# Masked decays split over two buffers on GpSimd, and the state's mask applied by ScalarE: a scan kernel on eight cores

**Profile.** How to read it: one execution, slowest core, us unless ns; L and a number is a source line. 1 busy time by engine, 2 the same in 40 slices (tenths; PEclk the granted TensorE clock), 3 DMA queues, 4 the chain that set the end, 5 groups by cost and what they waited for, 6 DMA issues and landing times.

```text
span 837.3 us, 17216 instructions; the slowest of 8 cores (835.6 to 837.3 us)
## 1 busy us (share of the span) xinstructions
PE 746.1 (89%) x6768; PEld 617.5 (74%) x6768; DVE 721.4 (86%) x1167; ACT 603.7 (72%) x1215; POOL 218.1 (26%) x213
## 2 busy tenths in 40 slices
PE   0399598999999999999999999999989995899995
PEld 0254486778788777877787887788777785799995
DVE  4789499999999999999999999999994643499996
ACT  0264569797977888797878888797877851588884
POOL 2004632112112221211122321112122100155655
PEclk9999798999999999999999999999999996899998
DMA  8800000000000000000000000000000001011111
GB/s 254 267 1 1 0 1 2 2 20 2 20 2 20 12 11 20 1 20 2 20 2 21 20 2 20 2 20 2 21 3 18 21 1 41 11 58 57 58 58 67
DMA packets 17776, 24.67 MB, mean 29 GB/s; under 512 B 2816, under 2 KB 14240, under 8 KB 17312
## 3 DMA queue, kind: packets, MB, share of 16 engines
q1 hardware_dynamic: 17696, 23.57, 8.8%
HBM read 17.28 MB, written 6.29 MB: 28 GB/s over the span
## 4 chain that ended last, share of the span: by engine, by line
PE 73%; ACT 12%; issue 5%; DVE 5%; DMA 2%; POOL 1%; SPq 1%; DVEq 0%; POOLq 0%; ACTq 0%
PE proj L571 13%; PE proj L523 9%; PE proj L560 8%; PE turned L805 5%; PE y_sums L680 5%; PE y_sums L690 4%; PE ring L725 3%; PE ring L815 3%; PE y_sums L815 3%; PE turned L705 3%; PE turned L579 2%; ACT y_affine L845 2%; PE proj L510 2%; PE y_sums L673 2%; ACT x_d L845 2%
## 5 line engine op out<-in xcount | busy, mean ns | idle before, releaser
L1146 DVE SCALAR_TENSOR_TENSOR conv_out<-conv_in,w_conv,conv_out 128x512 f32<-128x512 f32 x336 | 260.8, 833 | 6.0 <-ACT conv_out L845 6.0
L428 POOL TENSOR_TENSOR ln_rs<-ln_vm,minus_half 128x1 f32<-128x1 f32 x32 | 17.6, 551 | 450.9 <-DVE ln_vm L1374 450.9
L571 PE MATMUL proj<-gate,w_out 128*128 128x256 f32 x540 | 121.8, 380 | 1.0 <-DVE xb L1202 0.7
L571 PEld LDWEIGHTS proj<-gate,w_out 128*128 128x128 f32 x540 | 101.2, 190 | 15.5 <-issue 2.1
L845 ACT ACT_TABLE_LOAD x66 | 84.7, 1283 | 2.5 <-PEq L1482 1.3
L845 ACT ACTIVATE y_affine<-turned,chan 128x128 f32<-128x128 f32 x192 | 70.2, 462 | 1.4 <-PE turned L579 1.4
L845 ACT ACTIVATE gate<-proj 128x512 f32<-128x512 f32 x48 | 28.3, 589 | 59.4 <-PE proj L560 59.1
L845 ACT ACTIVATE state_diag<-state 32x512 f32<-32x512 f32 x96 | 59.8, 623 | 1.3 <-DVE state L1342 0.6
L845 ACT ACTIVATE x_d<-conv_out,d_chan 128x128 f32<-128x128 f32 x192 | 59.3, 393 | 0.0
L560 PE MATMUL proj<-xz_hi,w_z_hi 128*128 128x256 f32 x288 | 53.1, 293 | 4.3 <-issue 4.3
L680 PE MATMUL y_sums<-state_diag,cs 96*64 96x384 f32 x256 | 48.4, 499 | 8.7 <-ACT state_diag L845 8.7
(11 more groups left out here) (178 smaller groups left out, 1721.8 us busy)
## 6 DMA issues: line engine op xcount, KB each, us to landing
xb<-in_x SPq DMA_DIRECT2D x8, 768.0 KB, 13.1
xres<-in_x SPq DMA_DIRECT2D x16, 384.0 KB, 3.6
out<-gate SPq DMA_DIRECT2D x32, 192.0 KB, 1.9
gate<-in_w_xbc SPq DMA_DIRECT2D x1, 1152.0 KB, 9.7
conv_out<-in_w_z SPq DMA_DIRECT2D x1, 1152.0 KB, 10.0
w_out<-in_w_out SPq DMA_DIRECT2D x1, 1152.0 KB, 11.7
xres<-in_band_c SPq DMA_DIRECT2D x1, 220.5 KB, 2.9
mix<-in_to_group SPq DMA_DIRECT2D x2, 48.0 KB, 8.0
```

What stands on the lines that cost most here:

```text
L571: mm = e.matmul(proj[1][:, n * HALF:(n + 1) * HALF], w_out[:, k, m * P:(m + 1) * P], gate[:, h, k], start=(k == 0), stop=(k == ZC - 1))
L1146: e.scalar_tensor_tensor(out=acc, in0=conv_in[:, c, dy:ROWS + dy, dx:dx + W], scalar=w_conv[:, c, tap:tap + 1], in1=acc, op0=ALU.mult, op1 ...
```

**Timings so far.**

| | before |
|---|---|
| median of 3 runs | 839.73 us |
| profiled execution, its own time | 839.13 us |
| span of its slowest core (core 2) | 837.3 us (cores 835.6 to 837.3) |
| mean granted clock of that core | 0.972 |
| TensorE matmul busy | 746.1 us (89%) |
| VectorE busy | 721.4 us (86%) |
| ScalarE busy | 603.7 us (72%) |
| GpSimd busy | 218.1 us (26%) |
| chain that ended last | TensorE 73%, ScalarE 12%, issue 5%, VectorE 5% |

**Computes.**

```python
zxbcdt = xf @ W_in
xBC = silu(depthwise_conv3x3(xBC) + b_conv)          # 768 channels of x, 16 of B, 16 of C
L = jnp.exp(segsum(A))                               # decays inside a chunk of 64 tokens
Y_diag = jnp.einsum('bclhn,bcshn,bhcls,bcshp->bclhp', Cm, Bm, L, X)
states = jnp.einsum('bclhn,bhcl,bclhp->bchpn', Bm, decay_states, X)
new_states = jnp.einsum('bhzc,bchpn->bzhpn', decay_chunk, states)
Y_off = jnp.einsum('bclhn,bchpn,bhcl->bclhp', Cm, states, state_decay_out)
y = layernorm(Y_diag + Y_off + x_inner * D) * gamma + beta
y = (y * silu(z)) @ W_out
```

**Patch.**

- `a_tri` becomes `a_tri_hi`, one buffer, and `a_tri_lo`, two buffers in turn. GpSimd makes the low part for slot s + 1 when VectorE is about to begin y's statistics, ahead of the root; the high part stays behind the root and the read of slot s's.
- The instruction of VectorE that wrote `gained` (96x512) is gone. The two state updates read the unmasked product from `ring` in PSUM.
- `state` so holds both heads of a pair unmasked. ScalarE's copy into `state_diag` is six instructions in place of three, each of half the width, with a mask as scale.
- TensorE waits for the second state update of the slot before ahead of its first transposes; its wait for `gained` is gone.
- `w_dt` and `upto` lie in parts of `mix`, and `pair_mask` has 2 columns in place of 128.

```diff
-        a_tri = sb("a_tri", P, 2, CH, dtype=F32R)
+        a_tri_hi = sb("a_tri_hi", P, CH, dtype=F32R)
+        a_tri_lo = sb("a_tri_lo", P, 2, CH, dtype=F32R)
...
-            def mask_decays(n):
+            def masked(out, a):
+
+                e.tensor_tensor(out.rearrange("p (h l) -> p h l", h=HEADS), a.unsqueeze(2).to_broadcast([P, HEADS, CK]),
+                                upto_rel[:].unsqueeze(1).to_broadcast([P, HEADS, CK]), ALU.mult).then_inc(a_tri_ready, 1)
+
+            def mask_low(n):
+
+                masked(a_tri_lo[:, n % 2], a_lo[:, n * HEADS:(n + 1) * HEADS])
+
+            def mask_high(n):
 
                 e.wait_ge(decay_summed, START + n)
-                for part, src in enumerate((a_hi[:].bitcast(F32), a_lo[:])):
...
+                masked(a_tri_hi[:], a_hi[:, n * HEADS:(n + 1) * HEADS].bitcast(F32))
+
+            def before_stats(s):
+
+                t, i = s // SUBS, s % SUBS
+                if s == 0:
+                    e.wait_ge(state_added, START + 2)
+                elif i == 2 and t + 1 < TILES:
+                    pair, _, hi = CONV_PARTS[i][3][-1]
+                    e.wait_ge(conv_tap, (t + 1) * TPT + pair * TPP + hi)
+                else:
+                    e.wait_ge(rows_gated, START + s)
...
             def slot(t, u, i, first=False, top=False, left=0):
                 s = t * SUBS + i
+                if s + 1 < NSUB:
+                    if not first:
+                        before_stats(s - 1)
+                    mask_low(s + 1)
                 if not first:
                     ln_root(s - 1)
                 if s + 1 < NSUB:
-                    mask_decays(s + 1)
+                    mask_high(s + 1)
...
+                e.wait_ge(state_added, START + 2 * s)
                 if i == 0:
                     move_c(t, u)
...
-                e.wait_ge(state_gain, s)
                 e.wait_ge(a_tri_ready, s * 2 + 2)
...
-                    a = act(state_diag[own, :, :, g * P:(g + 1) * P], state[own], ACT.Copy)
+                    for half in range(2):
+                        at = g * P + half * HD
+                        a = act(state_diag[own, :, :, at:at + HD], state[own, :, :, half * HD:(half + 1) * HD], ACT.Identity,
+                                scale=pair_mask[own, half:half + 1])
                 a.then_inc(state_spread, 1)
...
-                e.tensor_tensor(gained[:], ring_banks[0:SG, :, 0:SJ * P].rearrange("p c (j d) -> p c j d", j=SJ),
-                                pair_mask[:].unsqueeze(1).unsqueeze(1).to_broadcast([SG, 2, SJ, P]), ALU.mult).then_inc(state_gain, 1)
-                e.wait_ge(state_gain, s + 1)
...
-                                                 in1=gained[:, 0, j], op0=ALU.mult, op1=ALU.add)
+                                                 in1=ring[0][0:SG, j * P:(j + 1) * P], op0=ALU.mult, op1=ALU.add)
...
-                                                 in1=gained[:, 1, j], op0=ALU.mult, op1=ALU.add)
+                                                 in1=ring[1][0:SG, j * P:(j + 1) * P], op0=ALU.mult, op1=ALU.add)
```

More of the change, by code:

```diff
@@ L141, in build @@
         w_z_lo = sb("w_z_lo", P, KC, DI, dtype=F32R)
-        w_dt = sb("w_dt", P, KC, Q)
         w_out = sb("w_out", P, ZC, C)
@@ L150, in build @@
         c_sel = sb("c_sel", P, P)
-        pair_mask = sb("pair_mask", SG, P)
-        gained = sb("gained", SG, 2, SJ, P)
+        pair_mask = sb("pair_mask", SG, 2)
         head_mask = sb("head_mask", SG, SG // NS)
@@ L155, in build @@
         neg_a = sb("neg_a", P, HEADS)
-        upto = sb("upto", P, P)
         upto_rel = sb("upto_rel", P, CK)
@@ L205, in build @@
         from_group = mix_flat[0:GROUPS, groups_at:groups_at + C]
+        upto_at = groups_at + C
+        upto = mix_flat[:, upto_at:upto_at + P]
+        w_dt = mix_flat[:, upto_at + P:upto_at + P + KC * Q].rearrange("p (k n) -> p k n", k=KC)
         bc_m = sb("bc_m", P, CK)
@@ L318, in build @@
         bc_stored = sem("bc_stored")
-        state_gain = sem("state_gain")
         state_spread = sem("state_spread")
@@ L367, in _ @@
             bufs = dict(
-                w_xbc=w_xbc, w_bc=w_bc[:], w_z=w_z, w_dt=w_dt[:], w_out=w_out[:], w_conv=w_conv[:],
-                b_conv=b_conv[:], chan=chan[:], d_chan=d_chan[:], head_mask=head_mask[:], c_sel=c_sel[:], pair_mask=pair_mask[:], dt_bias=dt_bias[:], neg_a=neg_a[:], upto=upto[:], upto_rel=upto_rel[:],
+                w_xbc=w_xbc, w_bc=w_bc[:], w_z=w_z, w_dt=w_dt, w_out=w_out[:], w_conv=w_conv[:],
+                b_conv=b_conv[:], chan=chan[:], d_chan=d_chan[:], head_mask=head_mask[:], c_sel=c_sel[:], pair_mask=pair_mask[:], dt_bias=dt_bias[:], neg_a=neg_a[:], upto=upto, upto_rel=upto_rel[:],
                 after=after, ones=ones, ident=ident[:], to_group=to_group, from_group=from_group, band_w=band_w,
@@ L434, in _ @@
             e.wait_ge(late_consts_loaded, 16 * len(LATE_CONSTS))
-            def mask_decays(n):
-                e.wait_ge(decay_summed, START + n)
-                for part, src in enumerate((a_hi[:].bitcast(F32), a_lo[:])):
[L440 to L443, removed]
+            def masked(out, a):
[4 more added lines that the diff above has]
+            def mask_high(n):
+                e.wait_ge(decay_summed, START + n)
+                masked(a_tri_hi[:], a_hi[:, n * HEADS:(n + 1) * HEADS].bitcast(F32))
[8 more added lines that the diff above has]
+                    e.wait_ge(rows_gated, START + s)
             acc = conv_out[:, 0, FIRST_POOL]
@@ L453, in _ @@
             e.wait_ge(softplus_step, SP_STEPS)
-            mask_decays(0)
+            mask_high(0)
+            mask_low(0)
             def slot(t, u, i, first=False, top=False, left=0):
                 s = t * SUBS + i
+                if s + 1 < NSUB:
+                    if not first:
+                        before_stats(s - 1)
+                    mask_low(s + 1)
                 if not first:
@@ L605, in sum_decays @@
             def sum_decays():
-                for mask, bank in ((upto[:], y_sums[:, 0]), (after, y_sums[:, 1]), (ones[:, 0], ring[0][0:SG]), (ones[:, 1], ring[1][0:SG])):
+                for mask, bank in ((upto, y_sums[:, 0]), (after, y_sums[:, 1]), (ones[:, 0], ring[0][0:SG]), (ones[:, 1], ring[1][0:SG])):
                     e.matmul(bank[:, 0:NSUB * HEADS], mask, a_dt, start=True, stop=True).then_inc(a_summed, 1)
@@ L720, in slot @@
                     e.wait_ge(w_z_lo_ready, 1)
-                e.wait_ge(state_gain, s)
                 e.wait_ge(a_tri_ready, s * 2 + 2)
                 for n in range(2):
-                    for part in range(2):
-                        mm = e.matmul(ring[n][:, 0:HB], after_r[:], a_tri[:, part, n * HB:(n + 1) * HB], start=(part == 0),
+                    for part, masked in enumerate((a_tri_hi, a_tri_lo[:, s % 2])):
+                        mm = e.matmul(ring[n][:, 0:HB], after_r[:], masked[:, n * HB:(n + 1) * HB], start=(part == 0),
                                       stop=(part == 1))
@@ L1462, in layout @@
         "c_sel": ((k // Q == m // Q) & (k % Q == m % Q + NS) & (m % Q < NS)).astype(f),
-        "pair_mask": (k[0:SG] % Q // NS == m // HD).astype(f),
+        "pair_mask": (k[0:SG] % Q // NS == m[:, 0:2]).astype(f),
         "dt_bias": np.tile(dt_bias, (P, 1)), "neg_a": np.tile(a_log, (P, 1)),
```

**Outcome.** Run time went up by 2.8%.

The changed kernel takes 863.96 us (median of 5 runs) beside 839.51 us for the kernel before (median of 5); the ratio is 1.0279, with a 95% interval of 1.0264 to 1.0294. It is slower by some 24 us, where 2.7 us were forecast. Some executions of these kernels are longer by some per cent, with a lower granted clock on some of their cores (two of the changed kernel's five, 880.75 and 877.37 us); ratios leave such executions out, and spans and rows are of cores without it.

What follows compares the result with a forecast made beforehand. The chain was taken to run through TensorE with two ScalarE detours a tile in tiles 0 to 5, VectorE holding slots 2 and 3 of tile 6. 7.1 - 3.7 - 0.7 = +2.7 us gave 842.4 us, range 836.5 to 846.5.

Steps and rivals of the forecast that it cites:

- The copy is on the path at two places in a tile.: Copy into `state_diag`: 0.6 us delay at TensorE's slot 2 wait, and from slot 3 down ScalarE's queue to slot 0's exponentials.
- Six half-width copies cost 0.6 us more a slot.: ScalarE's copy into `state_diag`: six copies of 256 columns at 0.41 us each, 2.5 us in place of 1.89.
- Thirteen such places at 0.6 us each, 7.1 us in all.: Places where the copy's delay is on the path: 7.8 us added, of which small slacks take 0.7.
- VectorE's gain is lost in most slots and gives back 3.7 us in tile 6 and 0.7 us in the first slot.: In most slots VectorE then waits for y's sums; two slots of tile 6 give about 3.7 us, the first slot 0.7.
- VectorE's gain 1.9 us a slot: VectorE, each slot: 0.67 us from removing `gained`, about 1.2 us from moving the low mask; near 1.9 us gained.
- TensorE's new wait for the second state update costs nothing.: TensorE: no cost expected, since the second update, now earlier, ends before y's sums do.
- The other side, copies that start 0.33 us apart: ScalarE's six copies cost 1.3 us in all against 4.4 given back, 836.6 us; chance of over 0.2% faster 0.24.

**Why the prediction was wrong: the delay was foreseen, what it does to the clock was not.**

Main cause: the state's mask turned ScalarE's copy of the state into its block-diagonal form from three instructions into six, 2.72 us in place of 1.89 in each slot (8 tiles of tokens, 4 slots in each). The six-part copy alone, put into the kernel before, gives the ratio 1.0272, beside 1.0279 for the whole change; with the copy alone put back to three parts, the kernel takes 834.73 us, 5.1 us below before (ratio 0.9941). The loss in tiles 1 to 5 has two shares. About 7.5 us are the delay itself. Another 6.3 to 11.4 us, by the core (11.0 us on the slowest), are TensorE's clock: while it waits for the copy in slot 2 of a tile it stood idle 1.28 us before and 2.1 us after, and behind the longer stretch its granted clock falls from 1.00 to 0.50 for up to about 7 us, in 29 of the 40 tiles 1 to 5 of the eight cores. Tiles with a full fall take 79.8 us and one without 76.65 us, so such a fall is worth 3.1 us. With 7 unused matmuls put into that wait, and nothing else altered, no fall came in these tiles, and each took 76.6 to 76.8 us; the one execution of that kernel in which no core had a lower clock took 853.77 us. In the last tile the copy's delay costs 2.4 us more, at a clock of 1.00.

The steps of the prediction:

- *The copy is on the path at two places in a tile.* Right for tiles 1 to 5: in the one that kept its clock on the slowest core, slot 0 is 0.5 us longer and slot 2 0.9 us. In the last tile TensorE waits for it in three slots, 0.7 to 0.8 us more in each.
- *Six half-width copies cost 0.6 us more a slot.* Mis-sized: 0.83 us. The spacing was put at 0.41 us, between that of three wide copies (0.63 us) and that of the instructions that scale x by D, which start 0.3 us apart though one lasts 0.39 us, so they overlap; the copies start 0.45 us apart at 0.49 us each and overlap less. The Trainium skill (ScalarE: Activation LUTs, What ACT_TABLE_LOAD costs) gives 186 ns plus 0.833 ns an element, and 93 ns more for an operand read by pointer such as this scale. An estimate by it is 492 ns for 256 elements, and the trace's mean of 495 ns agrees. The Trainium skill (the same section) also says that instructions back to back overlap by about 93 ns. By that estimate six would take 2.49 us; the trace has 2.72 us, and the measurement decides.
- *Thirteen such places at 0.6 us each, 7.1 us in all.* This is the step that failed. It priced an idle stretch of TensorE by its length alone. The delay was near that (1.5 us a tile against 1.2 in tiles 1 to 5, 2.4 us in tile 7); on the slowest core the clock behind it cost 11.0 us in tiles 1 to 5, more than their 7.6 us of delay, and the sum had no term for it. The Trainium skill (TensorE: Matmul & The Clock Gate, Part 1) says that the engine's clock depends on how busy it has been recently, with 1.2 GHz idle and 2.4 GHz busy. The traces agree: 0.50 behind the longer wait, and 1.00 in tiles 1 to 5 once unused matmuls filled it.
- *VectorE's gain is lost in most slots and gives back 3.7 us in tile 6 and 0.7 us in the first slot.* The total is near what three full-width copies show (4.4 us forecast, 4.7 us between the spans), but by luck in its parts: tile 6 gave 2.5 us, the first slot nothing (21.0 us, 20.9 before), tiles 1 to 5 gave 1.0 us, and 1.2 us lie behind the start of the last slot, a stretch whose length differs by 2 us between the cores of the kernel before. Nor was VectorE's gain 1.9 us a slot: it was busy for 47.2 us less, 1.5 us a slot. Beside the six-part copy little of it is left: the longer copy holds tile 6 in VectorE's place, and the tile goes from 73.0 to 72.7 us only.
- *TensorE's new wait for the second state update costs nothing.* Right: no wait of TensorE in the trace is put down to it.
- *The other side, copies that start 0.33 us apart:* did not come; they start 0.45 us apart.

Left open: tile 0 is 3.3 us longer on the slowest core (80.6 to 80.8 us on two cores, 78.3 to 78.7 us on the other six, 76.3 to 77.8 us before), and the clock is at 0.50 in parts of it before and after the change alike; how that splits between delay and clock was not taken apart. Nor is it shown what decides which tiles lose the clock: on core 1 of the changed kernel tile 3 kept it behind an idle stretch of 2.16 us, and with five parts tiles 1, 4 and 5 of one core lost it behind 1.84 us and tiles 2 and 3 did not. The shares of the moved low mask and of the instruction that was taken off VectorE in the 5.1 us were not measured apart.

**What to carry to other kernels.**

Before an engine off the main path is made slower, look for the places where TensorE already waits for it, and count two costs there: the delay, and the clock, if the wait becomes so long that the granted clock falls behind it; a row of windows of a few us around the wait shows it. A mask that costs one instruction on an engine with slack is cheap beside one that doubles the number of instructions on the engine that TensorE waits for. When a change has several parts, the part that adds work should be run alone: here it was the whole loss, and the rest was a gain of 0.6%, measured in a kernel that leaves the mask out.

**What the runs showed of the hardware.**

- TensorE kept its clock at 1.00 behind an idle stretch of 1.28 us in all of tiles 1 to 5 of all eight cores; behind 1.84 us it lost it in 24 of 40 such tiles, and behind 2.1 to 2.2 us in 29 of 40. A lost clock came back within some 7 us of work, in some tiles in half of that, and cost up to 3.1 us.
- TensorE did 12 extra matmuls of 128 columns in slot 2 of each tile (24 instructions, 2.9 us), and the kernel was faster than without them (860.04 us, ratio 1.0240 to before, in place of 863.96 us, ratio 1.0279).
- Eight taps on VectorE took 7.82 us with two masks of GpSimd beside them, and 6.63 us with one.
